# A mixture-of-experts kernel: another order for the first superblocks, and five weight-load issues per expert

## What was changed

The load of an expert has five DMAs: the two halves of the rest of W1 go in one issue, and the bias bl is no longer loaded with Wl. It is part of the bias table instead, and TensorE adds it with one product per superblock, by a second copy of the owners that GpSimd spreads. The wait for a landing stands ahead of the register read. On VectorE the slots of superblock 2 are found after the W2 copies and the hidden copy of superblock 1, W2 of superblock 2 is copied ahead of W3 of superblock 1, the answer tables are made in two parts, the routing weights are scaled later, and the first turn of the loop is written out. TensorE gathers superblock 2 behind the W2 products of superblock 1, and sums the answers in two parts.

```diff
-LOAD_DMAS = 7
+LOAD_DMAS, LOADS = 5, 2
...
-            for g in range(2):
-                sp.dma_start(into(g * EMB, (g + 1) * EMB, W1_AT + EHID, HALF),
-                             at("L0_ffn_W1")[:, 128:D, g * HALF:(g + 1) * HALF].rearrange("o p h -> p o h")).then_inc(loaded, 16)
+            sp.dma_start(into(0, 128, W1_AT + EHID, HALF),
+                         at("L0_ffn_W1")[:, 128:D, :].rearrange("o p (g h) -> g (o p) h", g=2)).then_inc(loaded, 16)
...
-            sp.dma_start(into_2(BOT, BOT + 1, WL_AT, D), at("L0_ffn_bl").unsqueeze(1)).then_inc(loaded, 16)
...
                 load_expert(sp, expert, k % WBUF, k % WBUF_2, s_ld[k % 2], wl_copied)
-                if (k - EARLY) % 2 == 1 and k + 1 < E:
-                    pair = next_pair(k + 1)
                 if k > EARLY:
                     tell_loaded(k - 1)
+                if (k - EARLY) % LOADS == LOADS - 1 and k + 1 < E:
+                    found = next_loads(k + 1)
...
+                pool.tensor_copy(own_l[:, :, :], owner_T[:, bass.ds(at, LANES)].unsqueeze(2).to_broadcast([3 * E, LANES, GROUP]))
...
             fetch_w2(found, None, 0, s_w2d)
             fetch_w2(found, None, 1, s_w2b)
-            find_slots(1)
             dve.wait_ge(s_b3, 1)
             dve.tensor_copy(b3_of[:, :], bank[5][0:BOT, 0:TC])
-            copy_h1(1)
             ring_slot(slot_of[0:1, 1, 0:TC], bank[6][0:1, NUMBER * TC:(NUMBER + 1) * TC], WBUF_2, lap_2)
             dve.nop(nofuse=True).then_inc(s_slot2, 1)
-            dve.wait_ge(s_xt, 2)
-            fetch_w3(slots(mybir.EngineType.DVE, 0, LANES, 1))
+            copy_h1(1)
+            find_slots(1)
...
+            find_answers(0)
+            await_weights(dve, weights_number(dve, LANES))
             fetch_w2(found[LANES:], 1, 0, s_w2d)
             fetch_w2(found[LANES:], 1, 1, s_w2b)
+            dve.wait_ge(s_xt, 2)
+            fetch_w3(slots(mybir.EngineType.DVE, 0, LANES, 1))
             dve.wait_ge(s_ans, 1)
+            copy_h2(1)
+            copy_h1(2)
+            dve.wait_ge(s_sc, 16 * 2 * NC)
+            find_answers(1)
...
             turn_hidden(1, bh1, s_h1, bank[2], s_t1)
-            gather_block(1, bank[7])
             add_b2(1)
             w2_half(1, 0)
             w2_half(1, 1)
+            gather_columns(1, 0, bank[7])
+            gather_columns(1, 1, bank[7]).then_inc(s_xt, 1)
...
+                pe.matmul(bank[6][:, 0:D], own_l[:, :, :].rearrange("p j s -> p (j s)"), eb_bf[:, BL_AT:], start=True, stop=False)
                 for j in range(LANES):
-                    ins = pe.matmul(bank[6][lane(j), 0:D], bzT[:, lane(j)], work_wl[:, j, :], start=True, stop=True)
+                    ins = pe.matmul(bank[6][lane(j), 0:D], bzT[:, lane(j)], work_wl[:, j, :], start=False, stop=True)
```

More of the change, by code:

```diff
@@ L51 @@
 ARENA = WBUF * EXPERT_N + LANES * (EXPERT_N + EXPERT_N2)
-B3_AT, B1_AT, BIASES = EHID, EHID + BOT, EHID + BOT + EHID
+B3_AT, B1_AT, BL_AT, BIASES = EHID, EHID + BOT, 2 * EHID + BOT, 2 * EHID + BOT + D
 NUMBER, ACTIVE, SPENT, SPENT_2 = range(4)
 X2_SP = 4
+LOADED = EARLY + -(-(E - EARLY) // LOADS) * LOADS
 NQ = 42
@@ L174, in fusion_kernel @@
         ot = attn("ot", [TC, 2, D]); rz = attn("rz", [TC, NC, 2, HPH])
-        qkv_w = before_blocks("qkv_w", [DH + 1, 2, 3 * D]); proj_w = before_blocks("proj_w", [DH + 1, 2, D])
-        eb_rest = qkv_w[0:3 * E, :, :].rearrange("p k n -> p (k n)")[:, 0:BIASES]
+        qkv_proj = before_blocks("qkv_proj", [DH + 1, 8 * D])
+        qkv_w = qkv_proj[:, 0:6 * D].rearrange("p (k n) -> p k n", k=2); proj_w = qkv_proj[:, 6 * D:].rearrange("p (k n) -> p k n", k=2)
+        eb_rest = qkv_proj[0:3 * E, 0:BIASES]
         fc1_w = before_blocks("fc1_w", [DH, 2, HID]); fc2_w = before_blocks("fc2_w", [128, 6, D])
@@ L180, in fusion_kernel @@
         lnw = sb("lnw", [DH, 4, 2])
-        sc = routing("sc", [TC, NC, E + 2]); sm = sb("sm", [TC, NC]); top = routing("top", [TC, NC, 8])
+        by_room = sb("by_room", [SLOTS, NC * (E + 2)]); by = by_room[:, 0:D]; sc = by_room[0:TC, :].rearrange("p (c e) -> p c e", c=NC); sm = sb("sm", [TC, NC]); top = routing("top", [TC, NC, 8])
         topi = routing("topi", [TC, NC, 8]).bitcast(U32); tw = sb("tw", [TC, NC, 2])
@@ L193, in fusion_kernel @@
         slot_row = until_w3("slot_row", [TC, 2 * SLOTS]); hot_slot = until_w3("hot_slot", [TC, NC, 2 * SLOTS])
-        number_of = sb("number_of", [1, TC], I32); slot_of = sb("slot_of", [1, 2, TC + LANES], I32); load_of = sb("load_of", [1, E + 1, 3], I32); total = sb("total", [1, 3], I32);
+        number_of = sb("number_of", [1, TC], I32); slot_of = sb("slot_of", [1, 2, TC + LANES], I32); load_of = sb("load_of", [1, LOADED, 3], I32); total = sb("total", [1, 3], I32);
         ring = arena[:, 0:WBUF * EXPERT_N].rearrange("p (s n) -> p s n", n=EXPERT_N)
@@ L202, in fusion_kernel @@
         work_w3 = work[:, LANES * EXPERT_N:LANES * (EXPERT_N + WL_AT)].rearrange("p (j k f) -> p j k f", j=LANES, k=4)
-        work_wl = work[0:BOT + 1, LANES * (EXPERT_N + WL_AT):LANES * (EXPERT_N + EXPERT_N2)].rearrange("p (j f) -> p j f", j=LANES)
+        work_wl = work[0:BOT, LANES * (EXPERT_N + WL_AT):LANES * (EXPERT_N + EXPERT_N2)].rearrange("p (j f) -> p j f", j=LANES)
         gelu_of_one = sb("gelu_of_one", [1, 1])
@@ L207, in fusion_kernel @@
         bx = sb("bx", [SLOTS, D]); bxT = sb("bxT", [128, 3, SLOTS]); bz = sb("bz", [SLOTS, BOT])
-        bzT = sb("bzT", [BOT + 1, SLOTS]); by = sb("by", [SLOTS, D])
+        bzT = sb("bzT", [BOT, SLOTS])
         bh1 = sb("bh1", [SLOTS, 4, 128]); bh2 = norm_room[:, 0:EHID].rearrange("s (k p) -> s k p", k=4)
         bh1T, bh2T = (an_room[:, i * EHID:(i + 1) * EHID].rearrange("p (k s) -> p k s", k=4) for i in range(2))
-        eb_bf = sb("eb_bf", [3 * E, BIASES], BF16); own = sb("own", [3 * E, LANES, GROUP], BF16)
+        eb_bf = sb("eb_bf", [3 * E, BIASES], BF16); own = sb("own", [3 * E, LANES, GROUP], BF16); own_l = sb("own_l", [3 * E, LANES, GROUP], BF16)
         b3_of = sb("b3_of", [BOT, TC])
@@ L344, in tell_loaded, with next_loads @@
                 sp.nop(nofuse=True).then_inc(s_kl, 1)
-            def next_pair(k):
+            def next_loads(k):
                 _, found = nc.values_load_multi_w_load_instructions(
-                    load_of[0:1, k:k + 2, :].rearrange("p o t -> p (o t)"), [mybir.EngineType.SP], min_val=0, max_val=E - 1)
-                return found[0:3], found[3:6]
+                    load_of[0:1, k:k + LOADS, :].rearrange("p o t -> p (o t)"), [mybir.EngineType.SP])
+                return [(nc.s_assert_within(found[3 * i], 0, E - 1, skip_runtime_bounds_check_because="an expert's number, worked out as a rank among all experts"),
+                         nc.s_assert_within(found[3 * i + 1], 0, E - 1),
+                         nc.s_assert_within(found[3 * i + 2], 0, E - 1)) for i in range(LOADS)]
             for k in range(EARLY):
@@ L360, in _ @@
             sp.wait_ge(s_sched, 1)
-            pair = next_pair(EARLY)
+            found = next_loads(EARLY)
             for k in range(EARLY, E):
-                expert, spent, spent_2 = pair[(k - EARLY) % 2]
+                expert, spent, spent_2 = found[(k - EARLY) % LOADS]
                 sp.wait_ge(s_w2b, spent)
@@ L434, in _ @@
                 pool.dma_start(eb[i * E:(i + 1) * E, B3_AT:B1_AT], a["L0_ffn_b3"]).then_inc(s_bl, 16)
-                pool.dma_start(eb[i * E:(i + 1) * E, B1_AT:], a["L0_ffn_b1"]).then_inc(s_bl, 16)
+                pool.dma_start(eb[i * E:(i + 1) * E, B1_AT:BL_AT], a["L0_ffn_b1"]).then_inc(s_bl, 16)
+                pool.dma_start(eb[i * E:(i + 1) * E, BL_AT:], a["L0_ffn_bl"]).then_inc(s_bl, 16)
             for i in range(3):
@@ L461, in _ @@
             link(pool.memset(oT[DH:DH + 1, 1, :], 1.0))
-            link(pool.memset(bzT[BOT:BOT + 1, :], 1.0))
             link(pool.memset(bxT[:, 1:3, :], 0.0))
@@ L480, in _ @@
                 rstd_last(c)
-            pool.wait_ge(s_bl, 16 * 9)
+            pool.wait_ge(s_bl, 16 * 12)
             link(pool.tensor_copy(eb_bf[:, :], eb[:, :]))
@@ L513, in fetch_wl @@
                 pool.nop(nofuse=True)
+                pool.tensor_copy(own_l[:, :, :], owner_T[:, bass.ds(at, LANES)].unsqueeze(2).to_broadcast([3 * E, LANES, GROUP]))
                 for j in range(LANES):
                     ins = pool.tensor_copy(work_wl[:, j, :],
-                                           ring_2[0:BOT + 1, bass.ds(found[j], 1), WL_AT:WL_AT + D].rearrange("p o f -> p (o f)"))
+                                           ring_2[0:BOT, bass.ds(found[j], 1), WL_AT:WL_AT + D].rearrange("p o f -> p (o f)"))
                 ins.then_inc(s_wlc, 1)
@@ L537, in _ @@
             nb = blocks(pool)
+            spread_owners(2, LANES)
             pool.wait_ge(s_xt, 2)
@@ L540, in _ @@
             fetch_wl(1, 0)
-            spread_owners(2, LANES)
             spread_owners(3, 2 * LANES)
@@ L829, in _ @@
             dve.wait_ge(s_tab, 1)
```

(74 more changed lines are left out.)

## The computation

```python
scores = softmax(xt @ gate_w.T)
topk_w, topk_idx = top_k(scores, 2)
topk_w = topk_w / (topk_w.sum(-1, keepdims=True) + 1e-20)
h = gelu(einsum('nd,edh->enh', xt, W1) + b1[:, None, :])     # 192 -> 512
h = gelu(einsum('enh,ehg->eng', h, W2) + b2[:, None, :])     # 512 -> 512
z = einsum('eng,egb->enb', h, W3) + b3[:, None, :]           # 512 -> 64
out_all = einsum('enb,ebo->eno', z, Wl) + bl[:, None, :]     # 64 -> 192
y = (out_all taken at topk_idx * topk_w[:, :, None]).sum(axis=1)
```

## Baseline

| what | before |
|---|---|
| median of 3 runs | 300.31 us (298.72 to 302.8) |
| the profiled execution's own time | 300.86 us |
| its span | 299.2 us |
| TensorE (PE) busy | 246.5 us, 82% |
| VectorE (DVE) busy | 190.3 us, 64% |
| ScalarE (ACT) busy | 144.8 us, 48% |
| GpSimd (POOL) busy | 120.7 us, 40% |
| DMA moved | 62.15 MB, mean 208 GB/s |
| chain that ended last, by engine | PE 33%, sync queue (SPq) 29%, DVE 16%, issue 11% |
| chain, largest lines | SPq L347 8%, SPq L309 6%, PE L1395 5%, PE L1404 4%, SPq L314 4% |

### Its profile

How to read it: one execution, slowest core, us unless ns; L and a number is a source line. 1 busy time by engine, 2 the same in 40 slices (tenths; PEclk the granted TensorE clock), 3 DMA queues, 4 the chain that set the end, 5 groups by cost and what they waited for, 6 DMA issues and landing times.

```text
span 299.2 us, 7862 instructions
## 1 busy us (share of the span) xinstructions
PE 246.5 (82%) x2184; PEld 147.4 (49%) x2184; DVE 190.3 (64%) x558; ACT 144.8 (48%) x302; POOL 120.7 (40%) x218
## 2 busy tenths in 40 slices
PE   1998999997999965939969999999998399499700
PEld 1866777665888854817324334444433144154200
DVE  5799617776235278765957787788784448538206
ACT  2467711434232222470456787877770845674100
POOL 8999204101067940770203533555343015414310
PEclk9999999998599995795979999999999779869965
DMA  2244606999959900128587988889899789790024
GB/s 26 15 116 106 163 2 208 340 358 342 317 184 337 341 14 2 49 60 279 187 278 231 344 280 273 301 291 323 280 271 326 262 283 292 247 343 22 13 71 133
DMA packets 35669, 62.15 MB, mean 208 GB/s; under 512 B 9920, under 2 KB 26480, under 8 KB 31552
## 3 DMA queue, kind: packets, MB, share of 16 engines
q1 hardware_dynamic: 30240, 55.06, 56.3%
q0 software_dynamic: 2912, 5.14, 6.2%
q10 hardware_dynamic: 2496, 1.72, 1.9%
HBM read 57.23 MB, written 4.67 MB: 207 GB/s over the span
## 4 chain that ended last, share of the span: by engine, by line
PE 33%; SPq 29%; DVE 16%; issue 11%; DMA 3%; ACT 3%; DVEq 1%; POOL 1%; ACTq 0%; POOLq 0%
SPq L347 8%; SPq L309 6%; PE bank L1395 5%; PE bank L1404 4%; SPq L314 4%; DVE arena L613 3%; SPq L311 3%; DVE arena L609 3%; SPq L315 3%; SPq L313 3%; PE bank L1568 2%; SPq L307 2%; PE bank L1262 2%; PE bank L1235 2%; PE bank L1516 2%
## 5 line engine op out<-in xcount | busy, mean ns | idle before, releaser
L878 DVE COPY arena<-arena 128x1024 f32 x84 | 55.4, 728 | 9.5 <-SPq L344 6.0
L1568 PE MATMUL bank<-arena,an_room 128*32 128x512 f32 x448 | 56.0, 621 | 0.0
L1139 ACT COPY arena<-arena 128x768 f32 x56 | 43.8, 833 | 24.3 <-SPq L344 16.3
L515 POOL COPY arena<-ring 65x192 f32 x56 | 31.6, 603 | 58.7 <-PE bank L1600 43.0
L864 DVE COPY an_room<-bank 128x256 f32<-128x256 f32 x56 | 21.0, 419 | 20.6 <-PE bank L1550 18.9
L453 POOL TENSOR_TENSOR r<-var_e,minus_half 96x1 f32<-96x1 f32 (+2 forms) x12 | 7.7, 642 | 49.7 <-DVE var_e L627 46.9
L527 POOL DMA_INDIRECT expert_answers<-by,answer_no x14 | 13.7, 981 | 28.9 <-ACT by L1159 28.1
L1539 PE MATMUL bank<-arena,bxT 128*32 128x512 f32 x112 | 16.7, 669 | 10.3 <-ACT arena L1139 9.7
L1262 PE MATMUL bank<-arena 128*128 128x192 f32 x84 | 21.1, 385 | 4.3 <-ACT arena L1010 2.4
L1568 PEld LDWEIGHTS bank<-arena,an_room 128*32 128x32 f32 x448 | 12.3, 112 | 24.2 <-issue 22.6
L1262 PEld LDWEIGHTS bank<-arena 128*128 128x128 f32 x84 | 15.5, 216 | 8.2 <-DVE arena L613 3.2
(11 more groups left out here) (302 smaller groups left out, 478.3 us busy)
## 6 DMA issues: line engine op xcount, KB each, us to landing
arena<-in_L_ffn_W_dram SPq DMA_DIRECT2D x32, 1024.0 KB
arena<-in_L_ffn_W_dram SPq DMA_DIRECT2D x32, 256.0 KB
arena<-in_L_ffn_W_dram SPq DMA_DIRECT2D x64, 64.0 KB
ring<-in_L_ffn_W_dram SPq DMA_DIRECT2D x32, 128.0 KB
expert_rows<-arena SPq DMA_DIRECT2D x1, 1920.0 KB, 8.2
ring<-in_L_ffn_Wl_dram SPq DMA_DIRECT2D x32, 48.0 KB
bx<-expert_rows ACTq DMA_DIRECT2D x13, 96.0 KB, 5.2
arena<-in_L_attn_fc_w_dram POOLq DMA_DIRECT2D x2, 576.0 KB, 5.8
```

Source lines behind the costliest of these rows:

```text
L515: ins = pool.tensor_copy(work_wl[:, j, :], ring_2[0:BOT + 1, bass.ds(found[j], 1), WL_AT:WL_AT + D].rearrange("p o f -> p (o f)"))
L878: return dve.tensor_copy(work_w2[:, j, 2 * g:2 * g + 2, :].rearrange("p k f -> p (k f)"), ring[:, bass.ds(found[j], 1), W2_AT + g * 1024:W ...
L1139: return act.copy(work_w1[:, j, :], ring[:, bass.ds(found[j], 1), W1_AT:W2_AT].rearrange("p o f -> p (o f)"))
L1568: ins = pe.matmul(bank[1][lane(j), :], bh1T[:, k, lane(j)], work_w2[:, j, k, :], start=False, stop=(k == 3))
```

## Expected

From about 150 to 262 us the sync queue issuing expert weight loads was taken as the bound, with TensorE full up to the load at 216 us. Gains 4.8 + 4.5 - 0.5 = 8.8 us gave 291.5 us, 8 in 10 between 284 and 298.5.

## Measured

Run time went up by 6.0%.

The changed kernel takes 318.39 us (median of 10 runs, 315.94 to 320.65) against 300.6 us before (10 runs, 298.24 to 302.8): a ratio of 1.060, 95% interval 1.055 to 1.065. It is 18 us slower; the forecast was 291.5 us, 284 to 298.5.

A forecast was written before the change was run, and what follows sets the result against it.

The forecast's parts named there:

- two issues of about 0.66 us: Sync queue's expert weight loads: the change takes two issues from each expert, 1.3 us of some 5.9 us.
- 0.6 us per expert: Part of the 1.3 us issue saving taken as kept; over eight loads after the one at 216 us, 4.8 us.
- The DMA share: DMA engines already busy 0.85 to 0.88 of the time, so little more than a tenth is left there.
- The start: W2 products of superblock 1 before the gather, shorter VectorE wait at 153 us: TensorE estimated 4.5 us earlier.
- About 0.5 us in the end: Cost set against the gains: the bias product and one GpSimd copy more per superblock.
- the forecast's counter-case: Expert loads: landing waits ahead of each register read let the DMA engines run dry; part of the 302 us case.
- The forecast's way to the other side: Late gather delays superblock 1's third-weight copies, expert 11's load stalls, DMA engines run dry: 302 us; slower by over 2%: 0.07.
- stall of some 3 us: Load of expert 11 stalls some 3 us longer, as superblock 1's third-weight copies wait for the late gather.
- its sum: Whole kernel: 4.8 us from loads + 4.5 at the start - 0.5 = 8.8 us, from 300.3 to 291.5 us.

## Looking back

### Why the prediction was wrong

The forecast was 291.5 us, and the kernel took 318.39 us. The main cause is one line of the change: the rest of an expert's W1 goes in one issue whose source has an outermost dimension of 2, so that its 128 KB travel on 2 of the 16 DMA engines. The kernel before with this line alone took 320.18 us; the changed kernel with this line alone undone took 292.40 us.

**The step that failed: "two issues of about 0.66 us" taken from each expert, for a gain of 0.6 us per expert.** The forecast put a price on the issue and none on how the bytes are spread. In place of the gain, each expert's load took 1.1 us more (half of 14.35 - 12.08 us). An expert's other weights are 256 + 1024 + 128 + 48 = 1456 KB, 91 KB on each of 16 engines; the merged 128 KB add 64 KB to two of them. The early loads before ran at 355 GB/s in one stretch (65.0 to 69.6 us), 22 GB/s for each engine, and 155 KB at that rate are 7.1 us (an estimate); the trace has 14.35 us for two experts, against 12.08 us before. At the end of a pair's loads, from 188.6 to 190.0 us, the mean DMA share is 0.14 at 48 GB/s, close to two engines' 2/16 and 44 GB/s. After nine pairs the 31st expert's load starts 20.6 us late, and TensorE waits up to 15.85 us in one go for W1 (5.70 us before). In the same form of issue, 4 groups gave 299.86 us and 16 groups 292.95 us, at 280 and 306 GB/s where 2 groups have 243. The counts of DMA packets under 512 B, 8976, 9040 and 9425 with 2, 4 and 16 groups and 9936 with the merge undone, differ as one small packet per engine and issue would have it with 2, 4, 16 and 2 x 16 engines.

The Trainium skill has the rule, in "DMA: Bandwidth & Descriptors", section "Why a DMA increments its semaphore by 16 and not by 1": the number of engines is the largest up to 16 that divides the slowest dimension (of size over 1) of both access patterns, and each engine in use ends with a write to the semaphore. The packet counts agree, to one packet.

**The DMA share was read wrongly.** The forecast took 0.85 to 0.88 busy as a bit over a tenth of room. The share is a mean over 16 engines: from 150 to 250 us it fell from 0.87 to 0.75 while the DMA became the limit.

**The start was right in mechanism, with a term left out, and then lost.** 4.5 us were expected from the W2 products ahead of the gather, which no longer waits 4.31 us. The bias product that opens superblock 2 came 5.9 us earlier. Part of that is TensorE's clock, which the forecast left out: the gather took 3.06 us instead of 5.68, at a granted clock of 1.00 instead of 0.50. At superblock 3 only 0.3 us were left, since TensorE waited 4.66 us for its tokens, which landed 8.0 us after their issue. With the merge undone they landed within 3.0 us, and the lead at superblock 3 was 7.0 us.

**The bias product was priced too low.** "About 0.5 us in the end" was taken for it and a copy on GpSimd. L1533 and L1548 open a turn of the loop, and L1574 and L1589 are the next bias product in it. Timelines of TensorE, before and after (it is busy throughout; first the kernel before):

```profile
195.41 0.39 PE L1533 MATMUL bank<-eb_bf,own 96*128 96x512 bf16 x1
...
199.62 0.39 PE L1574 MATMUL bank<-eb_bf,own 96*128 96x512 bf16 x1
...
204.21 0.39 PE L1533 MATMUL bank<-eb_bf,own 96*128 96x512 bf16 x1
```

```profile
197.26 0.39 PE L1548 MATMUL bank<-eb_bf,own 96*128 96x512 bf16 x1
...
201.59 0.39 PE L1589 MATMUL bank<-eb_bf,own 96*128 96x512 bf16 x1
...
205.85 0.26 PE L1614 MATMUL bank<-eb_bf,own_l 96*128 96x192 bf16 x1
206.04 0.53 PE L1616 MATMUL bank<-arena,bzT 64*32 64x192 f32 x8
206.50 0.39 PE L1548 MATMUL bank<-eb_bf,own 96*128 96x512 bf16 x1
```

A superblock takes 9.24 us instead of 8.80, 0.44 us more each time TensorE sets the pace; that is 3.5 us over the eight from superblock 3 to 11. The new product (L1614) accounts for most of it, not all: 0.32 us come behind L1589, where it stands (4.91 against 4.59 us), and 0.12 us ahead of it (4.33 against 4.21 us), with a cause that stays open. With the merge undone, the 7.0 us of lead at superblock 3 had shrunk to 3.1 us at superblock 11 (227.47 against 230.59 us).

**The saving of 0.6 us per expert.** With the one issue spread over 16 engines, an expert's five issues gave 0.27 us per expert (11.54 us for two), and with two issues in its place, six in all, 0.14 us (11.80 us). With six issues and the register read ahead of the landing wait it was 0.57 us (10.95 us). Each of these is one profiled execution, and the times of the first two kernels spread over 3%, so it stays open whether this order costs load time, as the forecast's counter-case feared. It is not what made the kernel slow: with the register read alone put back ahead of the wait, the changed kernel took 319.97 us.

The forecast's way to the other side, 302 us with DMA engines that run dry, had the direction and neither the cause nor the size. Its stall of some 3 us is in the trace too: the 12th expert's W3 issue waits from 138.8 to 145.0 us for copies, 6.2 us against 3.5 us before, but the next expert's first issue comes at 148.61 us, 0.2 us later than before. That the kernel took 292.95 us with 16 groups and 292.40 us with the merge undone, close to the forecast's 291.5 us, does not bear out its sum: the lead at the start was larger than forecast, the measured gain per expert smaller and the bias product dearer. What stays open is how the gain of some 8 us with the merge undone divides between the start, the loads and the later changes on VectorE: these were not tried by themselves.

### What to carry to other kernels

Merging two DMAs saves an issue, but the outermost dimension of the merged pattern decides how many DMA engines carry it (here the source's: 2, 4 or 16): before counting the saved issues, look at that dimension, and keep it a multiple of 16 even if an issue more is needed. A load is as fast as its most loaded engine, so a mean DMA share that falls while somebody waits for a landing, or a change in the number of small packets that doesn't fit the number of issues, is the sign to look there. A product added to an engine that is full is to be priced per turn of the loop, by all that it adds to the turn. Work moved from behind a wait can gain more than the wait: the gather here also ran at twice the clock.

### What was not expected of the hardware

- An issue of 128 KB on 2 engines instead of 16 slows loads of 1.58 MB to 14.35 us for two, although it is a twelfth of their bytes; on 4 engines it is 12.38 us, on 16 engines 11.54 us.
- The sync queue itself is held by the full engines: the W2 issue behind the merged one took 3.10 us where it took 0.45 us before.
- The page's packet count shows how many engines an issue uses: 64 and 385 packets more for 32 experts when 2 groups become 4, and 4 become 16.
- A bias product of 0.26 us lengthened a full TensorE's turn by 0.44 us.
